# A two-layer attention and expert kernel: channel-outer DRAM layout of q, k and v, single-block normalisations on ScalarE, and filler matmuls

**Trace summary.** How to read it: one execution, slowest core, us unless ns; L and a number is a source line. 1 busy time by engine, 2 the same in 40 slices (tenths; PEclk the granted TensorE clock), 3 DMA queues, 4 the chain that set the end, 5 groups by cost and what they waited for, 6 DMA issues and landing times.

```text
span 924.4 us, 19239 instructions
## 1 busy us (share of the span) xinstructions
PE 761.4 (82%) x6098; PEld 668.5 (72%) x6099; DVE 427.2 (46%) x1007; ACT 297.6 (32%) x830; POOL 367.6 (40%) x795
## 2 busy tenths in 40 slices
PE   2999999999891999999981648997682799999990
PEld 1787888888680899999971427883672699999990
DVE  7105545557628333333326305998247433333324
ACT  3222545445523333333331330011210233333330
POOL 5753353330211566666640040000040566676640
PEclk9665899999975899999995778999755899999996
DMA  7382565564581111111103159400861111111115
GB/s 215 104 227 71 127 143 125 141 150 88 173 309 62 45 45 50 44 48 50 50 23 137 30 141 275 68 23 23 301 261 64 40 53 47 47 50 49 46 30 204
DMA packets 63186, 96.51 MB, mean 104 GB/s; under 512 B 28551, under 2 KB 46684, under 8 KB 63136
## 3 DMA queue, kind: packets, MB, share of 16 engines
q1 hardware_dynamic: 42208, 59.60, 22.7%
q0 software_dynamic: 20928, 36.25, 13.1%
HBM read 65.51 MB, written 31.52 MB: 105 GB/s over the span
## 4 chain that ended last, share of the span: by engine, by line
PE 64%; DVE 16%; DMA 6%; issue 5%; POOL 4%; ACT 2%; SPq 1%; DVEq 0%; POOLq 0%
PE ps L1367 14%; PE ps L1375 10%; PE ps L1379 6%; PE ps L735 5%; DMA qkvd<-arena 3%; PE ps L717 3%; PE ps L761 3%; DVE x_sb L1316 2%; PE ps L374 2%; PE ps L745 2%; PE ps L1358 2%; PE ps L1764 2%; PE ps L1746 2%; PE ps L781 2%; DVE arena L1660 2%
## 5 line engine op out<-in xcount | busy, mean ns | idle before, releaser
L1409 ACT ACTIVATE arena<-ps,b1s 128x128 f32<-128x128 f32 x468 | 129.5, 376 | 256.9 <-PE ps L1379 254.1
L1367 PE MATMUL ps<-arena 128*128 x936 | 165.4, 327 | 1.5 <-DVE rt L1281 1.5
L1367 PEld LDWEIGHTS ps<-arena 128*128 128x128 f32 x936 | 150.3, 190 | 2.4 <-issue 2.1
L1375 PE MATMUL ps<-xnT 128*128 128x128 f32 x936 | 120.1, 279 | 3.5 <-DVE xnT L1274 3.5
L1375 PEld LDWEIGHTS ps<-xnT 128*128 128x128 f32 x936 | 116.8, 195 | 4.8 <-DVE xnT L1274 4.8
L270 POOL TENSOR_TENSOR rstd<-veps,cst 128x8 f32<-128x8 f32 (+2 forms) x6 | 10.0, 1659 | 205.0 <-DVE veps L264 205.0
L597 DVE TENSOR_REDUCE rt<-ps 98x2 f32<-98x392 f32 x96 | 52.8, 561 | 78.8 <-PE ps L761 78.8
L1423 POOL TENSOR_TENSOR credit<-credit 1x1 f32<-1x1 f32 x306 | 58.1, 190 | 78.0 <-DVE rt L1281 33.4
L1431 POOL DMA_INDIRECT xnT<-xnd,gcur x78 | 79.1, 1014 | 16.3 <-issue 14.9
L1379 PE MATMUL ps<-xnT,rt 64*128 64x128 f32 x936 | 73.7, 290 | 0.0
L983 ACT ACTIVATE arena<-ps 98x392 f32<-98x392 f32 x96 | 46.9, 499 | 78.4 <-PE ps L781 77.7
(11 more groups left out here) (199 smaller groups left out, 1249.8 us busy)
## 6 DMA issues: line engine op xcount, KB each, us to landing
arena<-in_w SPq DMA_DIRECT2D x16, 576.0 KB, 8.6
arena<-in_w1a SPq DMA_DIRECT2D x16, 384.0 KB, 6.3
arena<-yd SPq DMA_DIRECT2D x8, 768.0 KB, 6.8
kk<-kd SPq DMA_DIRECT2D x48, 96.0 KB
qq<-qd SPq DMA_DIRECT2D x16, 264.0 KB
qd<-arena POOLq DMA_DIRECT2D x16, 224.0 KB, 5.3
qq<-qd SPq DMA_DIRECT2D x16, 192.0 KB
arena<-in_w1b SPq DMA_DIRECT2D x16, 192.0 KB, 6.9
```

Of the source, the lines that this page charges most:

```text
L1367: last = mm(ps[:, DOWN, 0:C], hidT[r][:, f, :], w2s[:, e, f, :], start=f == 0, stop=f == FT - 1)
L1375: mm(hidden(r, f), wcura[r][:, f * P:(f + 1) * P], xgT[:, 0, :], start=f < 2, stop=False, skip_group_check=True)
L1409: last = nc.scalar.activation(hidT[r][:, f, :], hidden(r, f), ACT.Gelu, bias=b1s[l][:, bass.ds(e * FT + f, 1)])
```

**Starting point.**

| | before |
|---|---|
| median of 3 runs | 928.06 us (927.88 to 931.53) |
| the profiled execution's own time | 926.22 us |
| its span in the profile | 924.4 us |
| mean granted TensorE clock | 0.876 |
| TensorE busy | 761.4 us (82%) |
| VectorE busy | 427.2 us (46%) |
| ScalarE busy | 297.6 us (32%) |
| GpSimd busy | 367.6 us (40%) |
| DMA | 96.51 MB, mean 104 GB/s |

**Task.**

```python
x = x + _L0_conv_ref(_ln_c(x), ...)     # windowed attention, windows of 14x14, 12 heads, relative positions
t = _to_tokens(x)                       # 2048 tokens of 192 channels
t = t + _L0_ffn_ref(_ln_t(t), ...)      # 8 experts, top 2, hidden size 768, gelu
x = x + _L1_conv_ref(_ln_c(x), ...)     # dilated attention, below
t = t + _L1_ffn_ref(_ln_t(t), ...)      # 8 experts, top 2
...
def _dilate_attention(q, k, v, head_dim, scale, ksz, dil):      # for dil in (1, 2, 3), 4 channel groups each
    qr = q.reshape(B, nh, head_dim, L)
    kp = _unfold(k, ksz, dil).reshape(B, nh, head_dim, kk, L)   # 3x3 neighbours at distance dil
    vp = _unfold(v, ksz, dil).reshape(B, nh, head_dim, kk, L)
    attn = jnp.einsum('bncl,bnckl->bnlk', qr, kp) * scale
    attn = jax.nn.softmax(attn, axis=-1)
    out = jnp.einsum('bnlk,bnckl->bnlc', attn, vp)
```

**Patch.**

- `qkvd` has the channel as its outermost dimension. The weight `wqkv1` has its output columns in another order, so that a unit's 96 rows are channel by channel. A unit is then stored by one DMA where it was one or two.
- The loads come in another order: values behind the queries and keys of the next dilation.
- In the normalisations of the last two layers moments, power and root are made for one block at a time. ScalarE applies them, as scale and bias of an Identity activation; VectorE makes the bias.
- Of a pair of neighbours and a single one, the single product comes first.
- In the second router the transposes of a block no longer stand ahead of the logits of the block before.
- Matmuls whose result isn't used ("fillers") are put at the start, in the first attention's beginning, in both routers, and ahead of the last projection.

```diff
-        qkvd = dram("qkvd", [3 * len(DIL), HD, SPU, GRP, PIX])
+        qkvd = dram("qkvd", [HD, 3 * len(DIL) * SPU, GRP, PIX])
...
+        def block_scales(v, n, b):
+            ln_refine(v, n, range(b, b + 1))
+            nc.vector.scalar_tensor_tensor(offset[:, b], mv[:, b, :, 0], -1.0, rstd[:, b], ALU.mult, ALU.mult)\
+                .then_inc(s_("ln_offset"), 1)
+        def block_normalise(act, n, b):
+            act.wait_ge(s_("ln_offset"), (BLKS if n == 3 else 0) + b + 1)
+            if n == 2 and b >= 2:
+                act.wait_ge(s_("xn_free"), b - 1)
+            for j in range(TPB):
+                last = nc.scalar.activation(normed(n, b)[:, j, :], x_sb[:, b * TPB + j, :], ACT.Identity,
+                                            bias=offset[:, b, j:j + 1], scale=rstd[:, b, j:j + 1])
+            last.then_inc(s_("xn_ready" if n == 2 else "nx_ready"), 1)
...
# attn0_tensor
+            filler = rt[:, 2304:2304 + BT]
+            def keep_clock(bank, n):
+                for _ in range(n):
+                    mm(ps[:, bank, :], filler[:, 0:P], filler, start=True, stop=True)
+            pe.wait_ge(s_("filler_ready"), 1)
+            keep_clock(BANK["r2", 0], 9)
+            pe.wait_ge(s_("cst_in"), 16)
             for k in range(2):
                 transposes(0, k)
...
             queries_and_keys(0, 1)
+            keep_clock(BANK["r2", 0], 2)
             relatives(0, 2)
...
             for H in range(AHEAD):
                 for u in range(UNITS):
                     scores_for_max(H, u)
+                    mm(ps[:, PV, 0:2 * P], trib, maskb[:, 0, 0:2 * P], start=True, stop=True)
...
# moe_vector, behind the combination of block b
-                if l == 0 and b % 2:
+                if l == 0:
                     v.wait_ge(s_("combined"), b + 1)
-                    ln_attn1(v, b // 2)
+                    ln_moments(v, 2, range(b, b + 1))
+                    if b:
+                        block_scales(v, 2, b - 1)
+            if l == 0:
+                block_scales(v, 2, BLKS - 1)
...
# moe_tensor
-                nx_transpose(pe, l, 0)
                 for b in range(BLKS):
-                    if b + 1 < BLKS:
-                        nx_transpose(pe, l, b + 1)
+                    nx_transpose(pe, l, b)
+                    mm(ps[:, 5, :], ident, cst[:, 0:BT], start=True, stop=True)
                     router_logits(pe, l, b)
...
             last.then_inc(s_("ranks_mm"), 1)
+            for _ in range(6):
+                mm(ps[:, 0, :], ident, cst[:, 0:BT], start=True, stop=True)
...
             last.then_inc(s_("tables_mm"), 1)
+            for _ in range(4):
+                mm(ps[:, 0, :], ident, cst[:, 0:BT], start=True, stop=True)
...
+        UNIT = KC // HD
+        STORES = QKV_UNITS // len(DIL)
         def store_qkv(eng, phase):
-            for unit, lo, hi, row in units_of(phase):
+            for k in range(STORES):
+                unit, n = STORES * phase + k, ((2 - phase) * STORES + k) * UNIT
                 eng.wait_ge(s_("qkv_staged"), 2 * unit + 2)
-                to = qkvd[lo // SPU, :, lo % SPU:lo % SPU + hi - lo].rearrange("c b g x -> b c (g x)")
-                eng.dma_start(to, stage[row * HD:(row + hi - lo) * HD, unit]).then_inc(s_(f"qkv_out{phase}"), 16)
+                eng.dma_start(qkvd[:, n:n + UNIT].rearrange("c n g x -> c n (g x)"), stage[:, unit])\
+                    .then_inc(s_(f"qkv_out{phase}"), 16)
...
# attn1_sync
             load_qkv(sp, 2, 1)
-            load_qkv(sp, 2, 2)
-            for i in (1, 0):
-                sp.wait_ge(s_(f"qkv_out{position(i)}"), 16 * STORES[position(i)])
-                for t in range(3):
-                    load_qkv(sp, i, t)
+            sp.wait_ge(s_("qkv_out1"), 16 * STORES)
+            for i, t in ((1, 0), (1, 1), (2, 2)):
+                load_qkv(sp, i, t)
+            sp.wait_ge(s_("qkv_out2"), 16 * STORES)
+            for i, t in ((0, 0), (0, 1), (1, 2), (0, 2)):
+                load_qkv(sp, i, t)
...
# attn1_vector, values
                 for col in range(3):
+                    value_product(i, 3 * col + 2, next_term()).then_inc(s_("pv_term"), 1)
                     a_ = next_term()
...
-                    value_product(i, 3 * col + 2, next_term()).then_inc(s_("pv_term"), 1)
...
# attn1_vector, behind the projection of block b
-                if b % 2:
-                    v.wait_ge(s_("proj1_out"), b + 1)
-                    ln_moe(v, 1, range(b - 1, b + 1))
+                v.wait_ge(s_("proj1_out"), b + 1)
+                ln_moments(v, 3, range(b, b + 1))
+                if b:
+                    block_scales(v, 3, b - 1)
+            block_scales(v, 3, BLKS - 1)
...
# attn1_tensor, ahead of the transposes and the projection
+            for _ in range(9):
+                nc.tensor.matmul(ps[:, 4, :], ident, cst[:, 0:BT], start=True, stop=True)
...
# attn1_scalar
+            block_normalise(act, 2, 0)
             for b in range(BLKS):
+                if b + 1 < BLKS:
+                    block_normalise(act, 2, b + 1)
                 ln_copy(act, b)
...
+            for b in range(3):
+                copy_values(b)
+            block_normalise(act, 3, 0)
+            copy_values(3)
+            for b in range(BLKS):
+                if b + 1 < BLKS:
+                    block_normalise(act, 3, b + 1)
+                nx_copy(act, 1, b)
...
# layout
-    o["wqkv1"] = wd.reshape(KC, 3, KC)
+    o["wqkv1"] = wd.reshape(KC, 3, KC // HD, HD).transpose(0, 1, 3, 2).reshape(KC, 3, KC)
```

More of the change, by code:

```diff
@@ L123, in build @@
         newton = sb("newton", [P, BLKS, TPB])
+        offset = sb("offset", [P, BLKS, TPB])
         credit = sb("credit", [1, 16])
@@ L242, in build @@
         first, rest = range(1), range(1, BLKS)
-        TURNS = [(0, first), (0, rest), (1, range(BLKS - 1)), (1, range(BLKS - 1, BLKS)), (2, range(2)), (2, range(2, BLKS))]
-        TURNS += [(3, range(2)), (3, range(2, BLKS))]
+        TURNS = [(0, first), (0, rest), (1, range(BLKS - 1)), (1, range(BLKS - 1, BLKS))]
+        TURNS += [(2, range(b, b + 1)) for b in range(BLKS)]
+        TURNS += [(3, range(b, b + 1)) for b in range(BLKS)]
         def turn_of(n, bs):
@@ L875, in attn0_tensor @@
             pe.wait_ge(s_("pk_ready"), 1)
+            pe.wait_ge(s_(EMPTIED["r1", 0][0]), EMPTIED["r1", 0][1])
             for H in range(AHEAD):
@@ L1393, in moe_scalar @@
         def moe_scalar(act, l):
-            for b in (BLKS - 1,) if l == 0 else range(BLKS):
-                nx_copy(act, l, b)
+            if l == 0:
+                nx_copy(act, l, BLKS - 1)
             act.wait_ge(s_("shifted"), l + 1)
@@ L1449, in moe_pool @@
                     ln_power(pool, 1, range(BLKS - 1) if b == 0 else range(b, BLKS))
-                if l == 1 and b % 2 == 0:
-                    ln_power(pool, 3, range(b, b + 2))
+                if l == 1 and b == 0:
+                    for turn in range(BLKS):
+                        ln_power(pool, 3, range(turn, turn + 1))
                 pool.wait_ge(s_("nx_ready"), l * BLKS + b + 1)
@@ L1552, in load_qkv @@
             dst = (q1, k1, v1)[t]
-            src = qkvd[i * 3 + t].rearrange("c b g x -> (b g) c x")
+            src = qkvd[:, (i * 3 + t) * SPU:(i * 3 + t + 1) * SPU].rearrange("c b g x -> (b g) c x")
             edge = d if t else 0
@@ L1581, in attn1_sync @@
             sp.wait_ge(s_("edges_clear"), len(k_edges))
-            sp.wait_ge(s_("qkv_out0"), 16 * STORES[0])
+            sp.wait_ge(s_("qkv_out0"), 16 * STORES)
             load_qkv(sp, 2, 1)
-            load_qkv(sp, 2, 2)
-            for i in (1, 0):
-                sp.wait_ge(s_(f"qkv_out{position(i)}"), 16 * STORES[position(i)])
-                for t in range(3):
-                    load_qkv(sp, i, t)
+            sp.wait_ge(s_("qkv_out1"), 16 * STORES)
[4 more added lines that the diff above has]
+                load_qkv(sp, i, t)
             for i in LAST_FIRST:
@@ L1600, in attn1_pool @@
         def attn1_pool(pool):
-            for turn in range(2):
-                ln_power(pool, 2, range(2 * turn, 2 * turn + 2))
+            for b in range(BLKS):
+                ln_power(pool, 2, range(b, b + 1))
             pool.wait_ge(s_("edges_clear"), len(k_edges))
-            pool.wait_ge(s_("qkv_out0"), 16 * STORES[0])
+            pool.wait_ge(s_("qkv_out0"), 16 * STORES)
             load_qkv(pool, 2, 0)
@@ L1676, in values @@
                     for phase in range(3):
-                        v.wait_ge(s_(f"qkv_out{phase}"), 16 * STORES[phase])
+                        v.wait_ge(s_(f"qkv_out{phase}"), 16 * STORES)
                     for n in range(NN):
@@ L1839, in attn1_scalar, with copy_values @@
             value_sums(0)
-            for b in range(BLKS):
+            def copy_values(b):
                 act.wait_ge(s_("yl_mm"), b + 1)
@@ L1888, in _ @@
         def _(v):
+            nc.vector.memset(rt[:, 2304:2304 + BT], 1.0).then_inc(s_("filler_ready"), 1)
```

(1 more changed line is left out.)

**Outcome.** Change in run time: -3.3%.

| | before | after |
|---|---|---|
| median | 929.36 us (927.88 to 931.53, 4 runs) | 899.42 us (896.62 to 901.51, 4 runs) |
| ratio, 95% interval | | 0.9674 (0.9636 to 0.9712) |
| the profiled execution's own time | 926.22 us | 898.16 us |
| its span | 924.4 us | 896.3 us |
| mean granted TensorE clock | 0.876 | 0.909 |

The kernel became 30 us faster. Two lines of the page after: busy time by engine, and the granted clock in 40 equal slices.

The account below looks back on a forecast made before the run. The prediction took chains through small work and transfers, not one engine, as the bound. Its terms, 10 + 8 + 3.5 + 8 + 3 + 4 + 4 = 40.5 us, less 2 us, gave 928 - 38.5 = 889.5 us: 890 us, range 877 to 904.

Parts of the forecast that it names:

- the stretch of the stores' wait: Before the second attention: with 16 channels outside, the first phase's stores land in about 5 us, not 15.01: 10 us less.
- the second dilation's loads: In the full DMA stretch before the second dilation's keys: about 1 MB of values loaded late, stores issued earlier: 8 us less.
- single blocks ahead of q, k and v: Before q, k and v: one block left to transpose instead of two, and DVE loses the normalisation: 3.5 us less.
- the second router with the last projection: Before the second router: 8 us less from single blocks; fillers before the projection keep PE at its higher level: 3 us.
- the fillers in the two routers: In both routers: fillers halve the first expert's 2.93 us and a little behind it, 2 us each, 4 us together.
- the start: At the kernel's start: query and key products halve, and the later fillers give and take alike: 4 us less.
- the products that were to halve: At the start: the 6.97 us of query and key products should halve, within a term of 4 us.
- The second wait of before: In the second attention: the chain's wait until 573.3 us for the second dilation's keys, taken as bandwidth, queues full at 286 GB/s.
- little behind it: In the two routers: a little work behind the first expert's 2.93 us also shortens, within 2 us each.
- The way to no gain: Stores spread no better, 10 us stay; fillers run at the low level and hold up PE, 35 us more: 935 us.
- the prediction took off 2 us: Across the kernel: 2 us taken off the summed gain for fillers that end late.

**Why the prediction was right.**

**The outcome.** 890 us (877 to 904) was forecast, and 899.4 us was measured. The direction and the range held; the gain of 30 us is about three quarters of the 38.5 us summed up. Term by term, forecast and then measured between fixed events of the two traces: the stretch of the stores' wait 10 and 10.8 us, the second dilation's loads 8 and 0.5 us, single blocks ahead of q, k and v 3.5 and 2.3 us, the second router with the last projection 11 and 5.5 us, the fillers in the two routers 4 and 2.6 us, the start 4 and 6.3 us. One term was nearly empty and one was half, and the range was wide enough to hold that. That the start came out above its term is luck: the products that were to halve didn't.

**The main cause.** Three parts carry the gain, and for the first two the traces show where nearly all of it lies. The new store of q, k and v is worth 12.4 to 12.8 us: the new layout with its one store a unit, 16 channels outside, and nothing else of the change took the kernel from 929.9 to 917.1 us, and letting the store walk over its 6 units outside instead of its 16 channels put 12.4 us back on the changed kernel (911.9 us). The fillers are worth 12.7 us: without any of them the changed kernel took 912.1 us. The third part is the normalisation of single blocks on ScalarE: with pairs of blocks on VectorE again the changed kernel took 911.1 us. That is 10.6 to 15 us more, depending on what it is compared with, and its trace shows 5.4 us of it; the rest stays open. The parts can't be added up. Ahead of the second router's tables, taking the fillers away cost 7.0 us and taking the single blocks away 3.0 us, where both together had gained 5.5 us.

**The store: right, and too small.** The prediction held that the wait for the first phase's stores was poor spreading, from a DMA share of 0.22 in that stretch, and that it would fall from 15 to about 5 us. It fell to 3.3 us, at a share of 0.60. With 6 outside, in the same layout, it was 8.65 us at 0.30. Between these last two only the order of the walk differs, and with it the order of the rows in SBUF. The Trainium skill, "DMA: Bandwidth & Descriptors", section "Why a DMA increments its semaphore by 16 and not by 1", says that a transfer runs on the largest number of engines, up to 16, that divides the slowest dimension of both sides, and that for the stores which SyncE issues these are the lowest-numbered ones. By that rule the three kernels use 2, 4 or 6, then 6, then 16 engines, and the trace agrees in the order of the shares (0.22, 0.30, 0.60); no run here shows which engines they were. It would also explain why the six small stores of a phase before the change were waited for longer (15.01 us) than four of 6 units (8.65 us): stores of 2 and 4 units would queue on the same low-numbered engines. No run here tests that. The stores of the second phase, which GpSimd issues, gained less: in the changed kernel with the old order of loads, where they too have 16 outside, the wait for them was 11.41 us, against 12.32 us before the change.

**The order of the loads: the step that failed.** The prediction added 8 us for values loaded late and for stores issued earlier, "out of the full stretch" of bandwidth. With the order of before, the changed kernel took 900.1 us, the same as with the new one. Behind VectorE's first product of keys and queries the bound isn't the DMA any more but TensorE: in the changed kernel its channel sums of two dilations run 34.16 us in one piece. The whole stretch from that product until the value sums are back from DRAM lasts 100.9 us with either order, 101.4 us before the change. The second wait of before, until 573.3 us, had been counted as time to be won, but it was covered by channel sums that had to be done anyway. TensorE's timeline of the kernel before shows how little was open:

```profile
557.61 17.71 PE L1746 MATMUL ps<-arena,cst 128*128 128x192 f32 x96 [15.50 <-DVE arena L1632]
576.91 15.87 PE L1746 MATMUL ps<-arena,cst 128*128 128x192 f32 x96 [1.58 <-DVE arena L1632]
```

TensorE stood idle for 1.58 us between the sums of the first dilation and those of the second, so on top of what the first wait gave no more than this could be won. The prediction had no row of these channel sums, and so put 8 us on this wait.

**Normalisation ahead of q, k and v.** 3.5 us were forecast, 2.3 us came (29.2 to 26.9 us), for the reason given: one block to transpose, 1.94 us, where two took 3.66 us, and a shorter turn on VectorE.

**The second router and the last projection.** 8 us for single blocks and 3 us for the fillers were forecast; the stretch from the load of the value sums to the router's tables gave 5.5 us (50.9 to 45.4 us). Neither part does it alone: with fillers but pairs on VectorE it lasts 48.4 us, 2.5 us less than before, and with single blocks but no fillers 52.4 us, 1.5 us more than before. What was overlooked is ScalarE's order. Its timeline in the kernel after (start, busy us, work, idle before and what ended it):

```profile
640.38 1.32 ACT L1875 ACTIVATE rt<-ps 96x392 f32<-96x392 f32 x6 [3.26 <-PE ps L1803]
646.46 1.86 ACT L321 ACTIVATE xn<-x_sb,offset,rstd 128x192 f32<-128x192 f32 x4 [4.77 <-DVE offset L312]
648.23 1.27 ACT L1875 ACTIVATE rt<-ps 96x392 f32<-96x392 f32 x6
```

The first block's normalisation (L321) stands ahead of the copy of the last block's transposed values (L1875), and waits 4.77 us for VectorE. The last block's projection stands behind that copy. TensorE is idle for 3.11 us ahead of it and then runs it at the low clock: the granted clock is 0.52 in the stretch that follows, and the 16 instructions take 5.50 us where the last 16 took 2.63 us before the change.

```profile
643.00:649.50 6.50, 3.45 (x24) 3.15 (x22) 6.09 (x26) 3.04 (x10) 1.56 (x3) 0.89 1.05 399
649.50:655.10 5.60, 5.54 (x19) 5.43 (x19) 0.37 (x4) 1.86 (x5) 0.82 (x1) 0.52 1.02 407
```

That the copy put first would win some of this back is read from the trace and wasn't tried.

**Fillers in the routers.** 4 us were forecast. The stretches behind the two routers' tables are 1.5 and 1.1 us shorter than before, 2.6 us together, and 1.6 and 1.9 us shorter than in the kernel without fillers. The first tile's matmuls fell from 2.93 to 1.60 us as said; the "little behind it" was smaller.

**Fillers at the start.** 4 us were forecast, and 6.3 us came up to the first router's tables, which has that router's fillers in it. The step "the query and key products should halve" is only half right. TensorE's timeline and two stretches of the kernel after:

```profile
1.45 10.42 PE L862 MATMUL ps<-rt 128*128 128x512 f32 x18 [1.45 <-DVE rt L1926]
16.25 1.57 PE L715 MATMUL ps<-cst,xn 128*96 128x128 f32 x8 [4.37 <-DVE xn L297]
18.59 6.08 PE L723 MATMUL ps<-xnT,rt 96*128 96x512 f32 x8 [0.77 <-ACT xnT L1010]
```

```profile
12.00:16.00 4.00, 0.00 (x0) 0.00 (x0) 3.96 (x5) 0.00 (x0) 3.58 (x6) 1.00 1.06 291
16.00:20.00 4.00, 2.98 (x10) 1.99 (x11) 3.97 (x24) 1.19 (x2) 0.00 (x0) 0.58 0.44 98
```

The nine fillers end at 11.9 us, TensorE is idle for 4.4 us, and the granted clock is 0.58 in the next stretch, so the eight matmuls took 6.08 us where they took 6.97 us. The fillers had raised the clock: their longest instruction took 1.22 us and the median one 0.59 us, and the eight transposes right behind the gap took 1.57 us where they took 1.92 us. The clock of 1.00 in the first stretch can't be used for this. The column reads 1.00 at the start of every trace, also from 16 to 26 us of the kernel before, where the eight matmuls ran slower than here. The Trainium skill, "TensorE: Matmul & The Clock Gate", section "Part 1: The HAM clock gate (the "warmup" mystery)", says that the low level is the default and that activity releases it; the trace agrees: behind the gap the clock read 0.58, so the gap undid what the fillers had done. The gain lies further on, where 25 to 50 us ran at 0.86 in place of 0.58. With the fillers of the first attention alone left out the kernel took 900.5 us, and its interval overlaps that of the changed kernel, so what this part is worth in time stays open.

**The way to no gain** needed fillers that run at the low level and hold TensorE up, and a store that spreads no better. Neither came in that measure: 18 filler instructions at the start, some of them at the low level, took 10.42 us in time in which TensorE had nothing to do. A few fillers do stand in the chain of waits, two of the second router's with 0.86 us each and eight of the first attention's with 0.24 us each, 3.6 us in all, where the prediction took off 2 us.

**What to carry to other kernels.**

Look at the DMA share inside a wait for a store: here the waits at a share of 0.22 and 0.30 shrank when the store's outer dimension became 16, while fewer and larger transfers alone brought next to nothing. Before a second wait behind it is counted as gain, look for the work of another engine that covers it: how long that engine stands idle in it is the most that can be won on top. Fillers paid here where TensorE would wait anyway and small dependent matmuls followed at once; end them close to that work, and when work moves to another engine, check what stands behind it in that engine's queue.

**What the runs showed of the hardware that was not expected.**

- Four 384 KB stores issued by SyncE, of the same bytes to the same places in DRAM, were waited for 3.28 us with 16 steps outside and 8.65 us with 6 outside.
- A clock raised by 10.4 us of fillers (instructions of 0.59 us where the longest took 1.22 us) read 0.58 in the 4 us that followed 4.4 us without matmuls.
- Over a whole kernel the fillers moved the mean granted clock from 0.874 to 0.909 and the time by 12.7 us.
